# Distances per batch, moved from SBUF into the scan's tile, in an alignment and mixture-of-experts kernel

**Profile.** One profiled execution on the slowest core, in us unless ns is written; L12 is line 12 of the kernel. 1 busy time (PEld: TensorE's weight loads), 2 busy tenths in 40 slices (PEclk: granted clock), 3 DMA queues, 4 the chain that ended last, 5 costly groups with the idle time before them and its releaser, 6 DMA issues. The chain is left out here.

```text
span 961.3 us, 15966 instructions
## 1 busy us (share of the span) xinstructions
PE 644.6 (67%) x5046; PEld 579.7 (60%) x5046; DVE 538.4 (56%) x1777; ACT 341.5 (36%) x1113; POOL 334.3 (35%) x389
## 2 busy tenths in 40 slices
PE   0720000013588888878886289799999799999994
PEld 0510000011376666666665279799999799999994
DVE  4318885877466786677676325444455344444542
ACT  1310000000257867765775123233333233333331
POOL 4000000001870336044031237847648732234431
PEclk9965555557569999999999689999999899999997
DMA  8153111002640001001010174986595961121321
GB/s 222 46 82 61 24 34 19 2 12 71 191 133 1 12 13 56 2 29 39 2 51 29 55 224 105 291 232 209 125 264 170 284 160 22 33 33 24 66 38 16
DMA packets 83722, 83.67 MB, mean 87 GB/s; under 512 B 42856, under 2 KB 71760, under 8 KB 83536
## 3 DMA queue, kind: packets, MB, share of 16 engines
q0 software_dynamic: 26880, 60.11, 22.4%
q1 hardware_dynamic: 52288, 21.29, 9.9%
q10 hardware_dynamic: 4496, 1.57, 0.7%
HBM read 64.51 MB, written 18.38 MB: 86 GB/s over the span
## 5 line engine op out<-in xcount | busy, mean ns | idle before, releaser
L1046 PE MATMUL bank<-KZ,wsplit 128*128 128x256 f32 x1920 | 255.7, 287 | 14.1 <-POOL wsplit L573 12.6
L1046 PEld LDWEIGHTS bank<-KZ,wsplit 128*128 128x128 f32 x1920 | 243.3, 194 | 15.9 <-issue 15.9
L1421 DVE SCALAR_TENSOR_TENSOR bank<-bank,b2T,X 128x256 f32<-128x256 f32 x160 | 78.8, 493 | 189.4 <-ACT X L818 189.4
L818 ACT ACTIVATE X<-bank,b1T 128x256 f32<-128x256 f32 x160 | 75.8, 474 | 253.4 <-PE bank L1046 252.4
L1061 PE MATMUL bank<-wsplit,QT 128*128 128x256 f32 x960 | 140.7, 286 | 8.1 <-DVE QT L1406 5.8
L1061 PEld LDWEIGHTS bank<-wsplit,QT 128*128 128x128 f32 x960 | 123.4, 188 | 16.6 <-DVE QT L1406 10.1
L859 PE MATMUL bank<-CE,rowin 8*120 8x15 f32 x2 | 0.6, 366 | 147.0 <-DVE align L1157 147.0
L985 PE MATMUL bank<-ident,attention 128*128 128x128 f32 x384 | 69.6, 293 | 38.7 <-ACT attention L781 19.9
L553 POOL DMA_DIRECT2D raw<-in_W x24 | 19.7, 821 | 217.4 <-DVE r L1205 210.5
L859 PEld LDWEIGHTS bank<-CE,rowin 8*120 8x120 f32 x2 | 0.5, 292 | 147.4 <-DVE align L1157 147.4
L974 PE MATMUL bank<-KZ,QT 128*128 128x128 f32 (+1 forms) x256 | 82.5, 347 | 4.7 <-ACT KZ L740 4.7
(11 more groups left out here) (228 smaller groups left out, 1168.6 us busy)
## 6 DMA issues: line engine op xcount, KB each, us to landing
raw<-in_W POOLq DMA_DIRECT2D x24, 1024.0 KB, 6.5
wsplit<-in_W POOLq DMA_DIRECT2D x24, 1024.0 KB, 9.1
X<-expert_rows SPq DMA_DIRECT2D x21, 256.0 KB, 2.7
expert_rows<-padrow SPq DMA_DIRECT2D x8, 260.0 KB, 2.5
X<-in_x SPq DMA_DIRECT2D x8, 256.0 KB, 5.1
dist_skewed<-align SPq DMA_DIRECT2D x4, 512.0 KB
align<-dist_skewed SPq DMA_DIRECT2D x4, 512.0 KB, 6.6
out<-X SPq DMA_DIRECT2D x8, 256.0 KB, 2.1
```

The costliest lines, as they stand in the source:

```text
L818: act.activation(silu[:, f % 2, :], HB[f % 3][:, 0, :], ACT.Silu, bias=b1T[:, e, f:f + 1]).then_inc(s_silu, 1)
L1046: last = pe.matmul(HB[f % 3][:, j, :], w[:, c, o], x[:, c, :], start=(c == 0 and k == 0), stop=(c == 1 and k == 2))
L1421: dve.scalar_tensor_tensor(HB[f % 3][:, 0, :], HB[f % 3][:, 1, :], b2T[:, e, f:f + 1], silu[:, f % 2, :], ALU.add, ALU.mult).then_inc(s_hb, 1)
```

**Old kernel.**

| | before |
|---|---|
| median time (3 runs) | 960.72 us (957.42 to 963.34) |
| time of the profiled execution | 963.07 us |
| span of the profiled execution | 961.3 us |
| PE busy | 644.6 us (67%) |
| DVE (VectorE) busy | 538.4 us (56%) |
| ACT (ScalarE) busy | 341.5 us (36%) |
| POOL (GpSimd) busy | 334.3 us (35%) |
| mean granted TensorE clock | 0.858 of full speed |

**Reference program.**

```python
x_n = layernorm(x)                                  # per row: (x - m) / sqrt(v + 1e-5)
Dist = sqrt(max(|c|^2[:, None] + |x_n|^2[None, :] - 2.0 * c @ x_n.T, 0.0))
R[i, j] = Dist[i, j] + min(R[i-1, j], R[i, j-1], R[i-1, j-1])
path = backtrack(R)                                 # argmin of diagonal, up, left
x = x + add_at(path.j, c[path.i])
x = x + block(layernorm(x))                         # attention, then top 2 of 8 experts
```

**Change tried.**

- Statistics, reciprocal deviation, normalization and distances are one loop over batches on VectorE; the statistics are one batch ahead, and the last step of a distance two batches behind. The teacher's transposes come ahead of the student's and have a semaphore of their own.
- The squared norm of a normalized row is `D * v * rs * rs`, from the moments. It is added in PSUM by a product with the identity matrix. The ones matmuls and ScalarE's squares are gone.
- ScalarE takes the square root of a batch when its distances are there.
- GpSimd fills DS with 1e30. The 64 blocks (120 slots x 32 columns) then go from SBUF straight into DS, into one partition each: five of a batch on the SP queue, three on GpSimd's. The DRAM tensor, its four fills, eight stores and four loads are gone.
- The loads of weights on the SP queue come behind these transfers, and GpSimd's fill of KZ too. The scan waits for all 64 transfers.

```diff
 # SP queue
+            sp.wait_ge(s_cst, 1)
+            sp.dma_start(rcost[:, PADR - 1, 0:CW], bigt[0:B, 0:CW]).then_inc(s_fill, 16)
+            sp.wait_ge(s_ds, 1)
+            for b in range(B):
+                sp.wait_ge(s_dist, b + 1)
+                for c in range(NC - SW, NC):
+                    lane = LANES * b + NC - 1 - c
+                    sp.dma_start(DS[lane:lane + 1, c:c + T1, :], dd[:, b, c * CW:(c + 1) * CW]).then_inc(s_dst, 16)
...
-            for i in range(4):
-                sp.dma_start(dsk.rearrange("t p k -> t (p k)")[:, i * 1024:(i + 1) * 1024], bigt[:, :]).then_inc(s_fill, 16)
-            sp.dma_start(rcost[:, PADR - 1, 0:CW], bigt[0:B, 0:CW]).then_inc(s_fill, 16)
-            sp.wait_ge(s_fill, 80)
-            sp.wait_ge(s_dist, 1)
-            for b in range(B):
-                dst = bass.AP(dsk.tensor, b * LANES * CW + (NC - 1) * CW,
-                              [[P * CW, T1], [(P - 1) * CW, NC], [1, CW]])
-                sp.dma_start(dst, dd[:, b, :].rearrange("i (c k) -> i c k", c=NC)).then_inc(s_dst, 16)
-            sp.wait_ge(s_dst, 128)
-            for i in range(4):
-                n = SLOTS // 4
-                sp.dma_start(DS[:, i * n:(i + 1) * n, :],
-                             dsk[i * n:(i + 1) * n].rearrange("t p k -> p t k")).then_inc(s_dld[i], 16)
 # GpSimd
-            pool.memset(KZ[:, :, :, :].bitcast(fp32), 0.0)
+            pool.memset(DS[:, :, :], BIG).then_inc(s_ds, 1)
...
+            pool.wait_ge(s_ds, 1)
+            for b in range(B):
+                pool.wait_ge(s_dist, b + 1)
+                for c in range(NC - SW):
+                    lane = LANES * b + NC - 1 - c
+                    pool.dma_start(DS[lane:lane + 1, c:c + T1, :], dd[:, b, c * CW:(c + 1) * CW]).then_inc(s_dsp, 16)
+            pool.memset(KZ[:, :, :, :].bitcast(fp32), 0.0).then_inc(s_kz, 1)
 # ScalarE
+            deviation(0)
             for b in range(B):
                 q = b % 2
+                if b + 1 < B:
+                    deviation(b + 1)
...
-                act.activation(lnT[:, q], flat(pT[q]), ACT.Copy)
-                act.activation(sqT[:, q], flat(pT[q]), ACT.Square).then_inc(s_lnT, 1)
-            act.wait_ge(s_d2, B)
-            act.activation(dd[:, :, :], dd[:, :, :], ACT.Sqrt).then_inc(s_dist, 1)
+                act.activation(lnT[:, q], flat(pT[q]), ACT.Copy).then_inc(s_lnT, 1)
+                if b >= 2:
+                    distance(b - 2)
+            distance(B - 2)
+            distance(B - 1)
 # TensorE
                 for c in range(2):
                     pe.matmul(o, cT2[:, q, c * T1:(c + 1) * T1], lnT[:, q, c * S:(c + 1) * S], start=(c == 0), stop=False)
-                    last = pe.matmul(o, ones[:, 0:T1], sqT[:, q, c * S:(c + 1) * S], start=False, stop=(c == 1))
+                for u in range(2):
+                    last = pe.matmul(o[:, u * P:(u + 1) * P], bb[:, 2 * b + u:2 * b + u + 1].to_broadcast([P, T1]), ident[:, :],
+                                     start=False, stop=(u == 1))
 # VectorE
+            moments(0)
+            for b in range(B):
+                q, two = b % 2, slice(2 * b, 2 * b + 2)
+                if b + 1 < B:
+                    moments(b + 1)
+                dve.wait_ge(s_cp, b + 1)
+                if b >= 2:
+                    dve.wait_ge(s_d2p, b - 1)
+                dve.tensor_scalar(cT2[:, q].rearrange("p (c i) -> p c i", c=2), pC[q][:, :, 0:T1], -2.0, None, ALU.mult).then_inc(s_cT, 1)
+                dve.wait_ge(s_sd, b + 1)
+                link(dve.reciprocal(rs[:, two], sd[:, two]))
+                if b >= 2:
+                    dve.wait_ge(s_lnp, b - 1)
+                for u in (2 * b, 2 * b + 1):
+                    dve.tensor_scalar(LN[:, b % 2, u % 2, :], X[:, u, :], mv[:, u, 0:1], rs[:, u:u + 1],
+                                      ALU.subtract, ALU.mult).then_inc(s_ln, 1)
+                link(dve.tensor_tensor(bw[:, two], mv[:, two, 1], rs[:, two], ALU.mult))
+                dve.scalar_tensor_tensor(bb[:, two], bw[:, two], float(D), rs[:, two], ALU.mult, ALU.mult).then_inc(s_bb, 1)
+                if b >= 2:
+                    d2(b - 2)
+            d2(B - 2)
+            d2(B - 1)
...
-                if t % (SLOTS // 4) == 0:
-                    dve.wait_ge(s_dld[t // (SLOTS // 4)], 16)
+                if t == 0:
+                    dve.wait_ge(s_dst, 16 * B * SW)
+                    dve.wait_ge(s_dsp, 16 * B * (NC - SW))
```

More of the change, by code:

```diff
@@ L26 @@
 OFF = 1024.0
+SW = 5
 RW = D + META
@@ L51, in xattn_moe_kernel @@
         kind = "Internal"
-        dsk = nc.dram_tensor("dist_skewed", [SLOTS, P, CW], fp32, kind=kind).ap()
         rcost = nc.dram_tensor("cum_cost", [B, RROWS, S], fp32, kind=kind).ap()
@@ L81, in xattn_moe_kernel @@
         C = carve(T1, B, D)
-        bigt = carve(P, 1024)
+        bigt = carve(P, CW)
         work = at[0]
@@ L110, in xattn_moe_kernel @@
         lnT = carve(P, 2, 2 * S)
-        sqT = carve(P, 2, 2 * S)
         cT2 = carve(P, 2, 2 * T1)
@@ L166, in xattn_moe_kernel @@
         aa = sb("aa", [T1, B])
+        bb = sb("bb", [P, NT])
+        bw = sb("bw", [P, NT])
         mn = sb("mn", [P, CW])
@@ L255, in xattn_moe_kernel @@
         s_cT = sem("s_cT")
+        s_cp = sem("s_cp")
+        s_bb = sem("s_bb")
+        s_ds = sem("s_ds")
+        s_kz = sem("s_kz")
+        s_dsp = sem("s_dsp")
         s_aa = sem("s_aa")
@@ L260, in xattn_moe_kernel @@
         s_dst = sem("s_dst")
-        s_dld = [sem(f"s_dld{i}") for i in range(4)]
         s_slot = sem("s_slot")
@@ L282, in xattn_moe_kernel @@
         s_b = sem("s_b")
+        s_br = sem("s_br")
         s_st2 = sem("s_st2")
@@ L391, in _ @@
             for i, w in enumerate(("b1", "b2")):
-                sp.dma_start(brow[:, i, :], A[w].rearrange("e (f p) -> (e f) p", p=P)).then_inc(s_b, 16)
-            sp.wait_ge(s_cst, 1)
-            for i in range(4):
-                sp.dma_start(dsk.rearrange("t p k -> t (p k)")[:, i * 1024:(i + 1) * 1024], bigt[:, :]).then_inc(s_fill, 16)
-            sp.dma_start(rcost[:, PADR - 1, 0:CW], bigt[0:B, 0:CW]).then_inc(s_fill, 16)
-            sp.wait_ge(s_fill, 80)
-            sp.wait_ge(s_dist, 1)
-            for b in range(B):
-                dst = bass.AP(dsk.tensor, b * LANES * CW + (NC - 1) * CW,
-                              [[P * CW, T1], [(P - 1) * CW, NC], [1, CW]])
-                sp.dma_start(dst, dd[:, b, :].rearrange("i (c k) -> i c k", c=NC)).then_inc(s_dst, 16)
-            sp.wait_ge(s_dst, 128)
-            for i in range(4):
-                n = SLOTS // 4
-                sp.dma_start(DS[:, i * n:(i + 1) * n, :],
-                             dsk[i * n:(i + 1) * n].rearrange("t p k -> p t k")).then_inc(s_dld[i], 16)
+                sp.dma_start(brow[:, i, :], A[w].rearrange("e (f p) -> (e f) p", p=P)).then_inc(s_br, 16)
+            sp.wait_ge(s_fill, 16)
             loaded = 0
@@ L469, in _ @@
             pool.memset(ones[:, :], 1.0)
-            pool.memset(KZ[:, :, :, :].bitcast(fp32), 0.0)
             pool.memset(eps5[:, :], 1e-5)
+            pool.wait_ge(s_pool, 1)
+            pool.affine_select(out=ident[:, :], in_=ident[:, :], compare_op=ALU.not_equal, fill=1.0,
+                               base=0, pattern=[[-1, P]], channel_multiplier=1).then_inc(s_cst, 1)
+            pool.memset(DS[:, :, :], BIG).then_inc(s_ds, 1)
             pool.iota(iota0[:, :], pattern=[[1, S]], base=0, channel_multiplier=0,
@@ L475, in _ @@
                       allow_small_or_imprecise_dtypes=True)
-            pool.wait_ge(s_pool, 1)
-            pool.affine_select(out=ident[:, :], in_=ident[:, :], compare_op=ALU.not_equal, fill=1.0,
-                               base=0, pattern=[[-1, P]], channel_multiplier=1).then_inc(s_cst, 1)
             pool.memset(SS[:, 0, :], BIG).then_inc(s_pool, 1)
@@ L661, in _, with deviation, distance @@
             act.wait_ge(s_cst, 2)
-            act.wait_ge(s_var, 1)
-            act.activation(sd[:, :], mv[:, :, 1], ACT.Sqrt, bias=eps5[:, :]).then_inc(s_sd, 1)
+            def deviation(b):
+                act.wait_ge(s_var, b + 1)
+                act.activation(sd[:, 2 * b:2 * b + 2], mv[:, 2 * b:2 * b + 2, 1], ACT.Sqrt, bias=eps5[:, :]).then_inc(s_sd, 1)
+            def distance(b):
+                act.wait_ge(s_d2, b + 1)
+                act.activation(dd[:, b, :], dd[:, b, :], ACT.Sqrt).then_inc(s_dist, 1)
+            deviation(0)
             for b in range(B):
                 q = b % 2
+                if b + 1 < B:
+                    deviation(b + 1)
                 act.wait_ge(s_x[b], 32)
@@ L783, in _ @@
             act.wait_ge(s_vz, 1)
+            act.wait_ge(s_kz, 1)
             for name in PREP:
@@ L833, in dist @@
                 pe.wait_ge(s_cT, b + 1)
+                pe.wait_ge(s_bb, b + 1)
                 if b >= 2:
@@ L843, in _ @@
                 q = b % 2
-                pe.wait_ge(s_ln, 2 * b + 2)
                 pe.wait_ge(s_x[b], 32)
@@ L849, in _ @@
```

(34 more changed lines are left out.)

**Estimate beforehand.** The prediction took a serial chain of statistics, distances, square root, stores and loads before the scan as the bound. 8 + 7 x 4.3 = 38, root 43.5, plus 6 put the scan near 50 us: 960.7 - 20 = 940.7, range 931 to 952 us.

**Outcome.** Faster: a run takes 0.89% less time than it did.

| | before | after |
|---|---|---|
| median time (6 runs each) | 960.73 us (957.42 to 965.27) | 951.2 us (949.81 to 954.1) |
| ratio after / before, 95% interval | | 0.9911 (0.9887 to 0.9936) |
| time of the profiled execution | 963.07 us | 953.97 us |
| span of the profiled execution | 961.3 us | 952.2 us |
| DVE busy | 538.4 us | 540.4 us |

The kernel became 0.9% faster, about 9 us by the medians, where 20 us were forecast. The interval of the ratio is 6 to 11 us of gain.

A forecast was written before the change was run, and what follows sets the result against it.

The forecast's parts named there:

- The first batch enters TensorE near 8 us: Start of the loop: the first batch's transposes were to start near 8 us instead of 20.34 us.
- A batch takes 4.3 us, as before: Loop over batches: 4.3 us a batch was kept, putting the last transposes at 38 us.
- From the last transposes to the end of the last root: End of the loop: 4.9 us to the square root, then about 0.4 us for one batch's root, giving 43.5 us.
- From the last root to the scan 6 us, for the issue and landing of the last batch's eight transfers: Before the scan: 14.9 us from square root to scan were to shrink to 6 us, scan starting near 50 us.
- The rival's price: Transfers before the scan: 1.05 us for each of 64, 67 us in all, scan at 81 us, time 971 us; chance 0.04 (slower by over 1%).
- Nothing off for GpSimd's work under the scan, which may cost 1 to 4 us: During the scan: GpSimd work moved there might cost 1 to 4 us; the forecast made no allowance for it.
- All behind the scan shifts by the same amount: Everything after the scan's start was to come 20 us sooner, so 960.7 us becomes 940.7 us.

**Why the change brought 9 us and not 20.**

**Main cause.** The whole gain comes from the loop over batches, and the direct transfers take about half of it back, because the SP queue can't issue them as fast as the distances are made. With the loop alone, and the distances still moved through DRAM, the kernel took 943.1 us (ratio to the kernel before 0.9805, 0.9764 to 0.9845) and the scan started at 45.8 us. With the direct transfers alone it took 981.4 us (one run), against 962.3 for the kernel before on the same chip, and the scan started at 90.6 us. With both, it is 951.2 us, against 960.7 in its own series (952.1 in one run on that same chip), and 54.9 us. The reason is how long the SP queue needs to issue: 0.81 us for one of these transfers, 0.87 us from one to the next, 40 of them, 35 us from 18.3 to 53.3 us, while the last distance is there at 38.5 us. Moving 16 of the 64 transfers to GpSimd's queue, with nothing else changed, brought the scan to 48.9 us and the time to 943.8 us (ratio 0.9803, 0.9759 to 0.9848). In that kernel too, where the SP queue has pauses between batches, no issue took less than 0.81 us, so it is the issue itself and not a wait behind earlier ones.

**Point by point.** The prediction put the start of the scan at 50 us, from 70.3, and moved everything behind it by the same 20 us. The scan started at 54.9, and 5 us more were lost behind that. The median, 951.2 us, still lies within the range of 931 to 952, and that is luck: a step that was 10 us too short stood beside a loop that was 5 us better than forecast. The outcome, 0.9% faster, had been given a chance of 0.07.

- *The first batch enters TensorE near 8 us*: 8.86 us. Right.
- *A batch takes 4.3 us, as before*: too long. From the first to the last transposes it was 25.4 us for seven batches, 3.6 us each, and 3.5 us once four transposes took 0.66 us and no longer 1.11. The 4.3 us were a mean with slow first batches in it; the later ones of the kernel before took 3.8. From the last transposes to the end of the last root it was 4.2 us and not 5.5. The last root ended at 38.5 us instead of 43.5: 5 us better than forecast.
- *From the last root to the scan 6 us, for the issue and landing of the last batch's eight transfers*: this is the step that failed. It was 16.4 us. The term counted eight transfers and took it for granted that the queue would have kept up with the seven batches before. It cannot: five issues of 0.87 us are 4.4 us a batch, and a batch is made in 3.5 us. When the last distance is ready at 38.5 us, the queue still has 14.8 us of issues before it, some seventeen. A warning was at hand: the eight stores of the kernel before took 5.88 us to issue, 0.74 us each.
- *The rival's price*: the forecast's way to a slower kernel charged 1.05 us for each of 64 transfers on one shared resource. Those 1.05 us were an eighth of the time from the first store's issue to the first load's, of which issuing was 5.88 us and the rest the landing of the last store. The mechanism was near, a cost for each transfer whatever its size, but it lies with the issuing queue. GpSimd issues the same transfer in 0.53 us, and both queues issue at the same time.
- *Nothing off for GpSimd's work under the scan, which may cost 1 to 4 us*: it cost 1.4 to 1.6 us. From its first to its last slot's start the scan took 80.8 us, against 79.4 in the kernel before, and 79.2 with the four table products put behind it.
- *All behind the scan shifts by the same amount*: it did not, by 3.6 us, and the cause is open. Each kernel has two traces. The scan started at 70.3 and 68.0 us in the kernel before, at 54.9 and 55.2 in the changed one: a mean lead of 14.1 us, not 15.4. The longer scan takes 1.5 us of it (80.8 and 81.0 us against 79.4 twice). From the last slot's start to the end of the span it was 811.6 and 811.8 us before, 816.5 and 814.2 after: 3.6 us more, which leaves 9.0 us. The stretch from the last row maxima to the first expert is not a fixed part of them: it was 35.2 and 37.6 us in two traces of the kernel before. In the changed kernel's first trace TensorE stands at its lower level there (granted clock 0.50), with short bursts of matmuls between waits, and eight matmuls that took 1.96 us in the first trace of the kernel before take 3.75 us:

```profile
515.00:518.00 3.00, 2.26 (x20) 1.18 (x12) 0.28 (x2) 0.60 (x1) 1.92 (x3) 0.50 0.25 89
518.00:521.00 3.00, 2.17 (x5) 1.84 (x6) 0.69 (x1) 0.00 (x0) 0.00 (x0) 0.50 0.12 44
```

(windows of the changed kernel, columns as above.) The attention loop itself, from its first to its last row maxima, varied from 256.2 to 262.6 us over the eight traces of this study, with and without the new loop. But scatter is not all: from the last slot's start to the end it was 809.9 to 811.8 us in the three traces without the new loop, and 812.7 to 817.1 in the five with it. The stretch from the first expert on has the same order, 402.9 to 404.2 against 404.5 to 407.0 us. Which part of the change does this was not tested.

On "DMA: Bandwidth & Descriptors", section "Anatomy of one DMA — SWDGE (gpsimd) path", the Trainium skill puts the fixed part of a DMA at about 2.0 us, most of it the confirmation that the last byte has landed. This case's rows agree: 2.2 us (median) from the start of an issue to the landing on GpSimd's queue, which is the path that the section is on, and 2.4 on SP's, for 15 KB. Another table of that section has about 50 ns for the sequencer's dispatch and calls descriptor generation small. Here the issuing instruction lasted 0.53 us on GpSimd and 0.81 us on SP, and the measurement decides: the 2 us of many transfers overlap, the issues of one queue do not.

On "SBUF — State Buffer", section "SBUF: two separate sides", the Trainium skill has VectorE and GpSimd share a pair of ports by an exclusive lock, which a VectorE instruction with two SBUF inputs meets when GpSimd's instruction reads SBUF too. The trace agrees: scan instructions of 0.19 and 0.28 us took 0.62 to 0.73 us beside products of 0.73 us.

**What to carry to other kernels.**

Before a transfer is split into many, multiply the number of issues by the time of one issue on that queue (read from the rows of the queue, here 0.81 us), and compare it with the time in which the work that feeds them is made: a queue that needs 4.4 us for what is made in 3.5 us ends behind it however short each transfer is. One large store of many short pieces for each batch and a load back, 6.9 us here from the last root to the scan, can be the shorter way. And once the issues are spread over two queues, look at the landing times: they rose from 2.4 to 5 us where both issued at full pace. And ask what the last items of a pipelined loop do: they come closer together than its pace (three batches within 2.6 us here), so what follows them sees a burst.

**What the runs showed of the hardware.**

- The time of an issue on the SP queue did not follow the bytes: 0.38 us for the loads of x (256 KB), 0.48 us for 120 KB of teacher's rows, but 0.81 us for a 15 KB transfer in 120 runs of 128 bytes, also behind a pause. The store of 120 KB in 960 such runs took 0.33 us at first and up to 0.83 us when eight were issued back to back (first line, kernel before), but 0.32 us when most had a pause between them (second line, the loop over batches with the path through DRAM). So the store's issue grows when others stand right before it, and the direct transfer's does not need that; what sets its 0.81 us was not isolated.

```profile
L403 SPq DMA_DIRECT2D dist_skewed<-align x8: 333/808/829, 57.4 to 62.5; - x8
```

```profile
L396 SPq DMA_DIRECT2D dist_skewed<-align x8: 317/318/492, 20.6 to 38.9; - x8
```

- At the start, TensorE's times are those of its lower level. In the changed kernel four transposes took 1.11 us at 8.86 and 11.72 us and 0.66 us from 16.65 us on. Four such transposes take 1.12 us at 516.15 us too, where the granted clock reads 0.50:

```profile
516.15 1.12 PE L958 MATMUL bank<-ident,attention 128*128 128x128 f32 x4
```

  The views read 1.00 ahead of 14.7 us only because the trace's first record of the clock stands there, and a stretch without a record counts as full. The first record stands at 33.1 and 27.1 us in the two traces of the kernel before and at 21.2 us in the kernel with the late tables, and each time the matmuls take their short time from about there on. How many batches are caught changes from one execution to the next, and this moved the start of the scan by 1.3 to 2.3 us.
